# Delta-rule attention with two feed-forward blocks on eight cores: gates made per chunk, outputs scaled per token and projected one round late

## The chip, the cores and the metric

One Trainium2 chip, eight cores. Every core runs the same program on its own half of one of four sequences, with no traffic between cores. The time is that of the slowest core in device microseconds, as a median over runs.

## The reference

A two-layer model: layer 0 is gated delta-rule attention followed by a small mixture of experts (6, top 2), layer 1 the same attention in another weight layout followed by a feed-forward block whose weights are looked up in a 16-entry table. The part the change touches is the attention, here cut to what is computed per token `t` and head (16 key heads, 32 value heads, all of width 128):

```python
mixed = silu(causal_conv4(x @ W_qkv)); q, k, v = split(mixed)
beta = sigmoid(x @ W_b); g = -exp(A_log) * softplus(x @ W_a + dt_bias)
q = l2norm(q) * DK**-0.5; k = l2norm(k)
def step(S, inp):
    S = S * exp(gt); pred = einsum(kt, S)
    u = (vt - pred) * bt; S = S + outer(kt, u)
    return S, einsum(qt, S)
# layer 0: norm first, then the gate        # layer 1: gate first, then the norm
on = o * rsqrt(mean(o*o) + EPS) * silu(z)   # xg = o * silu(z); xg * rsqrt(mean(xg*xg) + EPS)
return on.reshape(B, T, 4096) @ W_out
```

with z = x @ W_z. All data is float32.

## The kernel before

Each layer is a **prologue** and a **loop**. The prologue normalizes x, makes all 16 keys (projection, convolution of four taps, silu), their products, and the q, v and z projections of the first four key heads. The loop then runs 16 **rounds** (`ITERS`): four groups G of four key heads (eight value heads, as two sets `g`), and in each group four chunks c of 128 tokens. In layer 1 only chunks 2 and 3 give outputs (`gives`, `out_at`), since the core needs only its window.

The order of work is written out by hand: each engine has its own `body(it, G, c)`, semaphores join them, and every engine works strictly in the order of its program.

A round `it` solves the triangular system of one chunk (L1406 `z32`, L1420 `dx`, L1430 and L1436, L1449 `x64`), applies the state (L1460 kS, L1466 qS), makes y (L1478), the state update and the outputs (L1486, L1491), turns and projects the outputs (L1510, L1519) and turns the next values (L1387). ScalarE moves results out of PSUM (L1584 after z32, L1567 the scaled values `vn`, L1605 and L1610 the last corner of X that L1460 waits for), VectorE makes the decay rows (L1706 diagonal, L1716 scan), masks, updates the state and adds outputs to x (L1819).

Into the first twelve rounds of a layer (G < 3) the **fill** is woven: head `a = it + 4` of the next group is projected by `heads.project` (L239), into two PSUM banks `pj` taken in turn. A projection of q or v is read by ScalarE (`begin_conv`, L248) and then by three VectorE instructions (`convolve`, L265), and only their end (`conved`) frees the bank; a projection of z is read once by ScalarE (`silu_z`, L278). The order before is `ORDER = (3, 0, 4, 1, 2)`: z of set 0, q, z of set 1, v0, v1. So q takes the bank between the two z, and the projection that has to wait for q's convolution is v0. z goes through HBM (`z_dram`) and comes back as `zT`.

The key norms are made anew in every round from squares on ScalarE (L1541), small VectorE steps and a power on GpSimd (L1842). The output norm is a factor `fac` (GpSimd, L1873) that VectorE applies to each 128x256 product while adding it to x (L1819, eight a round).

Of the kernel before, what the change touches and what calls it, by code (L numbers as in the profile page):

```python
# [34 lines left out]
PROJS = CONVS + GROUPS  # L35


ORDER = (3, 0, 4, 1, 2)
LAST_Z = 3
# [4 lines left out]
OUT_ORDER = (2, 3, 0, 1)  # L44
# [117 lines left out]
class AttentionTiles:  # L162
# [3 lines left out]
    def __init__(self, sb, m, L):  # L166
        self.w = sb("w", [P, WEIGHT_RING, KD, PROJS, P])
# [3 lines left out]
        self.z_out = sb("z_out", [P, GROUPS, SEQ])  # L171


class HeadProjections:
# [3 lines left out]
    def __init__(self, nc, m, L, d, tiles, sem, banks, first, held):  # L178
# [3 lines left out]
        self.q_all, self.v_all, self.z_out = tiles.q_all, tiles.v_all, tiles.z_out  # L182
# [3 lines left out]
        self.q_silu, self.v_silu, self.z_silu = sem("q_silu"), sem("v_silu"), sem("z_silu")  # L186
        self.z_stored = [sem(f"z_stored_g{g}") for g in range(GROUPS)]

    def made(self, a, t):

        return PROJS * (a - self.first) + ORDER.index(t)

    def bank(self, a, t):
        return self.banks[self.made(a, t) % len(self.banks)]
# [18 lines left out]
    def load_weights(self, sp, a):  # L213
        done = a - self.first - WEIGHT_RING
        if done >= 0:
            sp.wait_ge(self.proj_mm, PROJS * (done + 1))
        sp.dma_start(self.w[:, a % WEIGHT_RING, :, :, :], self.d[f"wx{self.L}"][a]).then_inc(self.w_in[a % WEIGHT_RING], 16)

    def store_gates(self, sp, a, g):
        G, b = divmod(a, LANE)  # L220
        sp.wait_ge(self.z_silu, GROUPS * (a - self.first) + g + 1)
        sp.dma_start(self.m.z_dram[self.L][G, self.out_at // P:, :, g, b, :].rearrange("c p n -> p c n"),
                     self.z_out[:, g, self.out_at:].rearrange("p (c n) -> p c n", n=P)).then_inc(self.z_stored[g], 16)

    def project(self, pe, a, t, k):

        if k == 0:
            if t == ORDER[0] and a - self.first >= self.held:
                pe.wait_ge(self.w_in[a % WEIGHT_RING], 16 * self.loads(a))

            if self.made(a, t) >= len(self.banks):
                r, n = divmod(self.made(a, t) - len(self.banks), PROJS)
                before = ORDER[n]
                if before < CONVS:
                    pe.wait_ge(self.conved, CONVS * r + before + 1)
                else:
                    pe.wait_ge(self.z_silu, GROUPS * r + before - CONVS + 1)
# [35 lines left out]
    def silu_z(self, act, a, g):  # L273
        act.wait_ge(self.proj_mm, self.made(a, CONVS + g) + 1)

        if a > self.first:
            act.wait_ge(self.z_stored[g], 16 * (a - self.first))
        self.nc.scalar.activation(self.z_out[:, g, self.out_at:], self.bank(a, CONVS + g)[:, 0:SEQ - self.out_at],  # L278
                                  ACT.Silu).then_inc(self.z_silu, 1)


def prologue(nc, m, L, d, tiles):
# [3 lines left out]
    PREP, LATE_PREP = 7, 5  # L286
# [11 lines left out]
    with ExitStack() as ctx:  # L298
# [12 lines left out]
        n2 = sb("lane_n2", [P, QUAD])  # L311
# [14 lines left out]
        spare_z = tiles.z_out[:, :, :].rearrange("p g n -> p (g n)")  # L326
# [13 lines left out]
        gains_t, beta_t = bk[0:VHEADS, 5, :], bk[0:VHEADS, 6, :]  # L340
        xnT = m.xT[:, :, HALO:]
        free_from = (0, 1, 4, 7) + ((2, 3, 5, 6) if L == 0 else (5, 2, 3, 6))
# [3 lines left out]
        joined, stats_ok, moments_ok, std_ok, rstd_ok, xn_ok = (sem(x) for x in (  # L346
            "lanes_joined", "ln_stats", "ln_moments", "ln_std", "ln_rstd", "xn_ok"))
# [5 lines left out]
        starts_ok, eps_ok, rest_ok, lanes_cleared = (sem(x) for x in (  # L353
            "starts_zeroed", "eps_ok", "rest_summed", "x_lanes_cleared"))
# [11 lines left out]
        t_out, tt_out, lk_out = sem("t_out"), sem("tt_out"), sem("lk_out")  # L366

# [45 lines left out]
        tile = lambda t: m.x[:, t, 0, :] if t < CHUNKS else x_rest[:, t - CHUNKS, :]  # L413
        with nc.Block() as block:
            @block.sync
            def _(sp):
# [56 lines left out]

                def store_late(G):
# [5 lines left out]
                if L == 0:  # L480
                    sp.dma_start(m.x[:, :, 0, :], d["x"].rearrange("t p d -> p t d")).then_inc(x_in, 16)
# [42 lines left out]
                else:  # L524
                    store_late(LATE[1])
                for a in range(LANE):
                    if a + WEIGHT_RING < LANE + HELD:
                        heads.load_weights(sp, a + WEIGHT_RING)
                    for g in range(GROUPS):
                        heads.store_gates(sp, a, g)  # L530
# [9 lines left out]
                for g in range(GROUPS):  # L540
                    sp.wait_ge(heads.z_stored[g], 16 * LANE)
# [10 lines left out]
            def _(pe):  # L552
# [104 lines left out]

                def lut_ffn():
# [34 lines left out]
                for a in range(LANE):  # L693
                    for t in ORDER:
# [11 lines left out]
            def _(act):  # L706
# [28 lines left out]
                def spread_gains(G):  # L735
# [3 lines left out]
                    if G >= 2:  # L739
                        act.wait_ge(prep, PREP * (G - 2) + 4)  # L740
# [63 lines left out]
                for a in range(LANE):  # L804
                    heads.silu_z(act, a, 0)
# [8 lines left out]
                    heads.silu_z(act, a, 1)  # L814
# [11 lines left out]
            def _(dve):  # L826
# [135 lines left out]
                def prepare(G):  # L962
# [8 lines left out]
                    nc.vector.tensor_scalar(n2[:, :], diagonal(Kk), NORM_EPS, None, ALU.add).then_inc(prep, 1)  # L971
                    dve.wait_ge(prep, before + 1)
                    nc.vector.reciprocal(rn2[:, :], n2[:, :]).then_inc(prep, 1)
# [1061 lines left out]
```

## Time and profile before

| | |
|---|---|
| median of 3 runs | 1202.79 us (1202.55, 1202.79, 1256.41) |
| profiled execution | 1191.33 us, span of its slowest core 1189.4 us |
| TensorE, VectorE, ScalarE, GpSimd busy | 83%, 75%, 59%, 38% of the span |
| granted TensorE clock of that core | 0.916 of full speed on average |
| layer 0: prologue, loop | 0 to 212 us, 212 to 657 us |
| layer 1: prologue, loop | 657 to 806 us, 806 to 1184 us |

The profiled execution is 11.5 us below the median; differences are read from its own time. A row of the timeline has the start, the duration, the engine, the line, what is written and read, the number of records, and in brackets the idle time before with what ended it. A float32 matmul leaves two records, so eight matmuls stand as x16.

### The profile page before, as it was taken

To read this page: it belongs to the slowest core of one execution; us is meant where nothing else is said; L and a number is where in the kernel's file an instruction comes from. 1 tells how busy PE (TensorE), PEld (TensorE's weight loads), DVE (VectorE), ACT (ScalarE), POOL (GpSimd) and SP (SyncE) were. 2 spreads that over 40 slices of the span, in tenths; PEclk is the share of its full clock that TensorE was granted. 3 is DMA by queue.
4 is the path that set the end of the run, shared out by engine and by line. 5 is a ranking of instruction groups with operands and counts; after the bars stand their busy time and mean duration, and the time that the engine had idled before them with its cause. 6 is when DMAs were issued, how large, how long until landed. Compare 5 with 4: busy or idle time off the path is not lost. (4 is left out here: it accounts for less than half of the span.)

```text
span 1189.4 us, 20857 instructions; the slowest of 8 cores (1172.6 to 1189.4 us)
## 1 busy us (share of the span) xinstructions
PE 990.7 (83%) x6852; PEld 731.2 (61%) x6852; DVE 893.8 (75%) x1835; ACT 698.8 (59%) x2125; POOL 457.1 (38%) x625
## 2 busy tenths in 40 slices
PE   4867985899989998998888477965899799899786
PEld 3444632577667766776787344733676677577675
DVE  5778996788788877887754768575888887788663
ACT  2547973666576667666644244245766757765742
POOL 1157002366077517641121106416624933851020
PEclk9888987999999999999788788887999999999888
DMA  8585245644573446343420458456564465434530
GB/s 218 120 235 150 94 139 119 192 121 129 156 211 113 110 140 216 99 131 95 129 80 22 154 147 224 116 160 183 151 202 135 120 192 170 120 100 125 149 101 10
DMA packets 197275, 165.87 MB, mean 139 GB/s; under 512 B 101584, under 2 KB 168016, under 8 KB 195792
## 3 DMA queue, kind: packets, MB, share of 16 engines
q1 hardware_dynamic: 180272, 156.14, 46.0%
q10 hardware_dynamic: 16896, 8.39, 2.5%
q8 instruction: 56, 0.92, 0.3%
q14 instruction: 51, 0.42, 0.1%
HBM read 119.54 MB, written 44.92 MB: 138 GB/s over the span
## 5 line engine op out<-in xcount | busy, mean ns | idle before, releaser
L239 PE MATMUL pj_l<-xT,w_l 128*128 128x512 f32 (+2 forms) x480 | 211.9, 565 | 2.2 <-DVE q_all_l L265 2.2
L1873 POOL TENSOR_TENSOR fac_l<-den_l,powers 128x4 f32<-128x4 f32 x48 | 48.0, 1007 | 223.5 <-DVE den_l L1809 223.1
L239 PEld LDWEIGHTS pj_l<-xT,w_l 128*128 128x128 f32 x480 | 85.8, 199 | 52.8 <-issue 43.2
L1077 POOL TENSOR_TENSOR late_t_l<-late_t_l,late_step_l 128x30 f32<-128x30 f32 (+9 forms) x180 | 111.7, 621 | 14.1
L265 DVE SCALAR_TENSOR_TENSOR v_all_l<-pj_l,taps_l,v_all_l 128x511 f32<-128x511 f32 x144 | 106.7, 743 | 9.5 <-ACT v_all_l L248 6.1
L1865 POOL TENSOR_TENSOR qd_l<-q_all_l,row_runs_l 128x512 f32<-128x512 f32 x40 | 52.0, 1321 | 153.7 <-PE kk_l L1373 153.6
L1075 POOL TENSOR_TENSOR late_step_l<-late_k,late_t_l 128x30 f32<-128x30 f32 (+9 forms) x180 | 103.4, 575 | 13.0
L1767 DVE TENSOR_SCALAR W_l<-gb_l 32x128 f32<-32x128 f32 x128 | 36.8, 287 | 74.1 <-PE gb_l L1420 71.1
L1519 PE MATMUL gb_l<-wo_l,gT_l 128*128 128x256 f32 x384 | 89.6, 383 | 2.1 <-ACT Z_l L1669 2.1
L1653 ACT ACTIVATE y_l<-gb_l 128x512 f32<-128x512 f32 x64 | 37.6, 597 | 90.3 <-PE gb_l L1478 90.2
L608 PE MATMUL bk_l<-xT,wk_l 128*128 128x512 f32 x128 | 73.7, 709 | 19.2 <-DVE keys_l L959 19.2
L959 DVE SCALAR_TENSOR_TENSOR keys_l<-bk_l,key_taps_l,keys_l 128x511 f32<-128x511 f32 (+2 forms) x96 | 71.2, 747 | 22.0 <-ACT keys_l L713 19.6
L1819 DVE SCALAR_TENSOR_TENSOR x<-gb_l,fac_l,x 128x256 f32<-128x256 f32 x192 | 77.4, 476 | 7.8 <-POOL fac_l L1873 6.7
L1716 DVE TENSOR_TENSOR_SCAN decay_l<-row_gains_l,diag_b_l 128x512 f32<-128x512 f32 x64 | 82.0, 1320 | 0.1
L1519 PEld LDWEIGHTS gb_l<-wo_l,gT_l 128*128 128x128 f32 x384 | 69.8, 190 | 14.8 <-ACT Z_l L1669 6.8
L1478 PE MATMUL gb_l<-vn_l,X_l 128*128 128x128 f32 x512 | 66.4, 284 | 8.4 <-ACT X_l L1610 5.5
L1567 ACT ACTIVATE vn_l<-kk_l,ncol_l 128x128 f32<-128x128 f32 x256 | 69.8, 399 | 0.0
L1478 PEld LDWEIGHTS gb_l<-vn_l,X_l 128*128 128x128 f32 x512 | 62.4, 198 | 12.0 <-issue 8.1
L1852 POOL TENSOR_SCALAR late_t_l<-late_k 128x1024 f32<-128x1024 f32 x6 | 22.3, 3724 | 121.5 <-POOLq L88 121.5
L239 PE MATMUL bk_l<-xT,w_l 128*128 128x512 f32 (+2 forms) x160 | 63.3, 556 | 5.9 <-ACT z_out_l L278 3.5
L1783 DVE SCALAR_TENSOR_TENSOR vn_l<-gb_l,run,vn_l 128x128 f32<-128x128 f32 x192 | 52.3, 343 | 20.2 <-PE gb_l L1460 20.2
L1669 ACT ACTIVATE Z_l<-gb_l 128x128 f32<-128x128 f32 x192 | 50.1, 292 | 27.0 <-PE gb_l L1510 27.0
(206 smaller groups left out, 2365.3 us busy)
## 6 DMA issues: line engine op xcount, KB each, us to landing
w_l<-in_wx SPq DMA_DIRECT2D x32, 640.0 KB, 5.6
row_gains_l<-rows_dram SPq DMA_DIRECT2D x32, 512.0 KB, 6.3
row_runs_l<-rows_dram SPq DMA_DIRECT2D x32, 512.0 KB, 7.6
zT_l<-z_dram SPq DMA_DIRECT2D x24, 512.0 KB, 6.0
k_dram<-keys_l ACTq DMA_DIRECT2D x32, 256.0 KB, 3.0
kk_dram<-key_kkS_l SPq DMA_DIRECT2D x32, 256.0 KB, 3.1
z_dram<-z_out_l SPq DMA_DIRECT2D x32, 256.0 KB, 2.6
kT_l<-k_dram SPq DMA_DIRECT2D x32, 256.0 KB, 2.9
```

The costliest lines, as they stand in the source:

```text
L239: ins = self.nc.tensor.matmul(self.bank(a, t)[:, 0:HALO + SEQ - at], self.w[:, a % WEIGHT_RING, k, t, :], self.m.xT[:, k, at:], start=(k = ...
L265: self.nc.vector.scalar_tensor_tensor(out, src, self.taps[:, a, t, i:i + 1], out, ALU.mult, ALU.add).then_inc(self.tap if i else self.conv ...
L608: ins = nc.tensor.matmul(pk[:, h % 2, :], wk[:, G, b, k, :], xnT[:, k, :], start=(k == 0), stop=(k == KD - 1))
L959: nc.vector.scalar_tensor_tensor(out, pk[:, h % 2, 0:SEQ - back], taps[:, h, i:i + 1], out, ALU.mult, ALU.add).then_inc(key_tap if i else ...
L1075: ops.tensor_tensor(prod, bcast(K[:, j, j + 1:], 2, j), bcast(t[:, j, 0:j], 1, below), ALU.mult).then_inc(solve, 1)
L1077: ops.tensor_tensor(t[:, j + 1:, 0:j], t[:, j + 1:, 0:j], prod, ALU.subtract).then_inc(solve, 1)
L1478: ins = nc.tensor.matmul(gb[:, 0, g, bank(b)], X[:, g, bank(b)], vn[:, g, bank(b)], start=True, stop=True)
L1519: ins = nc.tensor.matmul(gb[:, b // 2, g, (b % 2) * DIM:(b % 2 + 1) * DIM], gT[:, g, bank(b)], wo[:, b, g, :], start=True, stop=True)
L1567: ins = nc.scalar.activation(vn[:, g, bank(b)], kk[:, g, bank(b)], ACT.Copy, scale=ncol[:, b:b + 1])
L1716: nc.vector.tensor_tensor_scan(decay[:, g, :], gains[:, g, :], diag_b[:, g, :], 0.0, ALU.mult, ALU.add).then_inc(decay_ok, 1)
L1783: ins = nc.vector.scalar_tensor_tensor(vn[:, g, bank(b)], gb[:, 0, g, bank(b)], m.run[:, c, head:head + 1], vn[:, g, bank(b)], ALU.mult, A ...
L1819: nc.vector.scalar_tensor_tensor(xt, gb[:, b // 2, g, (b % 2) * DIM:(b % 2 + 1) * DIM], fac[:, g, b:b + 1], xt, ALU.mult, ALU.add).then_in ...
```

## The change

**Gates.** `z` is no longer projected per head over the whole sequence but per chunk, for all four heads of a set at once (`gates_of`), straight into the rounds where it is used: in layer 0 in all 16 rounds, in layer 1 in chunks 0 and 1 of each group (`makes_z`). Its weights `wz` come in one 1 MB load per group. The trip through `z_dram` is gone. The banks `pj` are still two, and the order in which they are taken is now the list `uses`.

**Outputs.** The output matmuls swap their operands, so that tokens lie on the partitions. ScalarE copies o (layer 0) or VectorE gates it (layer 1) into `o_tok`; squares are summed along the free axis (`square_outputs`), and ScalarE multiplies by the factor per token (`scale_outputs`). Then TensorE turns it (`turn_outputs`), it is gated (layer 0, VectorE) or copied (layer 1, ScalarE) into `gT`, and `project_out` sums all eight heads in one bank; VectorE adds once (`add_outputs`). From the factor on, all of this stands in the next round, for `p = it - 1`.

**Norms.** The key norms are computed once per layer: stored in the prologue, turned, and folded into `m.beta` and `m.ncol` (one power over 128x64 on GpSimd). ScalarE makes the diagonals, two rounds ahead.

**Smaller edits.** `m.x` has one lane instead of four, so the adds that join lanes go. The scaling of `wo` moves from chunk 0 to chunk 1.

```diff
-ORDER = (3, 0, 4, 1, 2)
...
+    def wait_for_bank(self, pe, a, t):
+        n = self.uses.index((a, t)) - len(self.banks)
+        if n >= 0:
+            b, u = self.uses[n]
+            if u in ("z0", "z1"):
+                pe.wait_ge(self.z_silu, self.z_made(b, int(u[1])) + 1)
+            else:
+                pe.wait_ge(self.conved, self.made(b, u) + 1)
...
+        uses = [(LANE, 0)]
+        for it in range(ITERS):
+            uses += [(it, "z0"), (it, "z1")] if makes_z(it) else []
+            uses += [(it + LANE, 1), (it + LANE, 2)] if it + LANE < KHEADS else []
+            uses += [(it + LANE + 1, 0)] if it + LANE + 1 < KHEADS else []
...
+                def gates_of(it, g):
+                    if (it, "z%d" % g) not in uses:
+                        return
...
+                    heads.wait_for_bank(pe, it, "z%d" % g)
+                    to = heads.bank(it, "z%d" % g)
+                    at = (c + out_at) * P + HALO
+                    for k in range(KD):
+                        if gate_first:
+                            ins = nc.tensor.matmul(to, m.xT[:, k, at:at + P], tiles.wz[:, k, g, :, :],
+                                                   start=(k == 0), stop=(k == KD - 1))
+                        else:
+                            for b in range(LANE):
+                                ins = nc.tensor.matmul(to[:, bank(b)], tiles.wz[:, k, g, b, :], m.xT[:, k, at:at + P],
+                                                       start=(k == 0 and b == 0), stop=(k == KD - 1), skip_group_check=True)
...
 (ScalarE, body)
                     copy_z32(it)
-                    if fill:
-                        heads.silu_z(act, a, 0)
+                    silu_z(it, 0)
                     scaled_values(it)
                     if fill:
                         heads.begin_conv(act, a, 0)
                     if not last:
-                        square_keys(it + 1)
-                    if fill:
-                        heads.silu_z(act, a, 1)
+                        copy_keys(it + 1)
+                    silu_z(it, 1)
...
                     copy_left(it)
+                    if p >= 0 and gives(p):
+                        scale_outputs(p)
                     if c > 0:
                         copy_corner(it)
...
+                    if gives(it):
+                        square_outputs(it)
...
+                    if it + 2 < ITERS:
+                        diagonals(it + 2)
...
+                def scale_outputs(p):
+                    for g in range(GROUPS):
+                        act.wait_ge(fac_ok[g], outs(p) + 1)
+                        for b in range(LANE):
+                            ins = nc.scalar.activation(o_tok[:, g, bank(b)], o_tok[:, g, bank(b)], ACT.Copy,
+                                                       scale=fac[:, g, b:b + 1])
...
+                def project_out(p):
...
+                    for g in range(GROUPS):
+                        for b in range(LANE):
+                            ins = nc.tensor.matmul(kk[:, 0, 0:DIM], gT[:, g, bank(b)], wo[:, b, g, :],
+                                                   start=(g == 0 and b == 0), stop=(g == GROUPS - 1 and b == LANE - 1))
...
+                def norm_columns():
+                    dve.wait_ge(n2_mm, 1)
...
+                pool.wait_ge(norms_ok, 1)
+                nc.gpsimd.tensor_tensor(m.ncol[:, :], key_n2[:, :, :, :].rearrange("p G b c -> p (G b c)"),
+                                        m.powers[:, 0, 0:1].to_broadcast([P, HGROUPS * LANE * CHUNKS]),
+                                        ALU.pow).then_inc(ncol_ok, 1)
```

TensorE in a fill round of layer 0 with c > 0, from z32 on. Before, the first L239 is q and the second is z of set 1, the third v0:

```order
L1406 MATMUL gb_l<-Te_l,ap_l 64x64 x8
L239 MATMUL pj_l<-xT,w_l 128x512 x2
L1420 MATMUL gb_l<-Z_l,Xd_l 64x64 x8
L1358 MATMUL kk_l<-eye,kT_l 128x128 x4
L239 MATMUL pj_l<-xT,w_l 128x512 x2
L1430 MATMUL gb_l<-eye,W_l 128x64 x8
L1436 MATMUL gb_l<-W_l,corner_a_l 64x64 x8
L1367 MATMUL kk_l<-eye,q_all_l 128x128 x4
L239 MATMUL pj_l<-xT,w_l 128x512 x2
```

TensorE at the same place now; L1418 is `gates_of`, sets 0 and 1:

```order
L1459 MATMUL gb_l<-Te_l,ap_l 64x64 x8
L1418 MATMUL pj_l<-xT,wz_l 128x128 x8
L1473 MATMUL gb_l<-Z_l,Xd_l 64x64 x8
L1368 MATMUL kk_l<-eye,kT_l 128x128 x4
L1418 MATMUL pj_l<-xT,wz_l 128x128 x8
L1486 MATMUL gb_l<-eye,W_l 128x64 x8
L1492 MATMUL gb_l<-W_l,corner_a_l 64x64 x8
L1377 MATMUL kk_l<-eye,q_all_l 128x128 x4
L236 MATMUL pj_l<-xT,w_l 128x512 x2
```

q (now L236) has moved to the end of the round before, and z of set 1 is the second user of `pj` after it.

ScalarE in the same round, from the copy after z32 (L1584) on, before:

```order
L1584 ACTIVATE Z_l<-gb_l 128x256
L278 ACTIVATE z_out_l<-pj_l 128x512
L1567 ACTIVATE vn_l<-kk_l,ncol_l 128x128 x8
L248 ACTIVATE q_all_l<-pj_l,taps_l 128x512
L1553 ACTIVATE ktok_l<-kk_l 128x512
...
L248 ACTIVATE v_all_l<-pj_l,taps_l 128x512
L1605 ACTIVATE X_l<-gb_l 64x8x64
L1610 ACTIVATE X_l<-gb_l 64x4x64 x2
```

And now, where L1642 is `scale_outputs`:

```order
L1665 ACTIVATE Z_l<-gb_l 128x256
L1625 ACTIVATE zT_l<-pj_l 128x512
L1601 ACTIVATE vn_l<-kk_l,ncol 128x128 x8
L245 ACTIVATE q_all_l<-pj_l,taps_l 128x512
L1584 ACTIVATE ktok_l<-kk_l 128x512
...
L245 ACTIVATE v_all_l<-pj_l,taps_l 128x512
L1686 ACTIVATE X_l<-gb_l 64x8x64
L1642 ACTIVATE o_tok_l<-o_tok_l,fac_l 128x128 x8
L1691 ACTIVATE X_l<-gb_l 64x4x64 x2
```

The silu ahead of the scaled values now reads a projection made in this round, and eight scalings stand ahead of the corner copy (now L1691).

## Rows read from the trace of the kernel before

**Rows 1.** Busy time of each engine in four stretches: both loops, their fill and last groups.

```profile
core 1: us, PE busy (x) PEld busy (x) DVE busy (x) ACT busy (x) POOL busy (x), PEclk, DMA share, GB/s
213.00:560.00 347.00, 330.81 (x2484) 241.69 (x2482) 279.41 (x592) 230.49 (x798) 170.62 (x225) 0.98 0.48 139
560.00:656.00 96.00, 83.00 (x729) 75.63 (x728) 58.51 (x148) 51.98 (x208) 18.94 (x17) 0.84 0.30 89
...
806.00:1070.00 264.00, 228.88 (x1923) 178.53 (x1924) 213.07 (x453) 174.23 (x573) 148.07 (x216) 0.96 0.52 152
1070.00:1172.00 102.00, 83.29 (x781) 73.07 (x780) 68.39 (x169) 57.14 (x216) 15.77 (x14) 0.88 0.39 110
```

**Rows 2.** Timeline of TensorE, layer 0, fill round with c = 2, and the next start.

```profile
270.26 0.69 PE L1406 MATMUL gb_l<-Te_l,ap_l 128*64 128x64 f32 x16
270.87 1.99 PE L239 MATMUL pj_l<-xT,w_l 128*128 128x512 f32 x4
272.79 0.68 PE L1420 MATMUL gb_l<-Z_l,Xd_l 64*64 64x64 f32 x16
273.40 0.66 PE L1358 MATMUL kk_l<-eye,kT_l 128*128 128x128 f32 x4
273.89 1.88 PE L239 MATMUL pj_l<-xT,w_l 128*128 128x512 f32 x4
...
277.20 1.95 PE L239 MATMUL pj_l<-xT,w_l 128*128 128x512 f32 x4
...
281.51 1.95 PE L1460 MATMUL gb_l<-S_l,kT_l 128*128 128x128 f32 x16
283.29 1.95 PE L1466 MATMUL gb_l<-qd_l,S_l 128*128 128x128 f32 x16
...
299.37 0.69 PE L1406 MATMUL gb_l<-Te_l,ap_l 128*64 128x64 f32 x16
```

**Rows 3.** Timeline of ScalarE around and in the same round.

```profile
267.42 2.47 ACT L1579 ACTIVATE ke_l<-ktok_l,decay_l 128x128 f32<-128x128 f32 x8
...
271.27 0.59 ACT L278 ACTIVATE z_out_l<-pj_l 128x512 f32<-128x512 f32 x1
271.75 2.18 ACT L1567 ACTIVATE vn_l<-kk_l,ncol_l 128x128 f32<-128x128 f32 x8
273.75 0.76 ACT L248 ACTIVATE q_all_l<-pj_l,taps_l 128x512 f32<-128x512 f32 x1
...
279.77 0.58 ACT L1605 ACTIVATE X_l<-gb_l 64x512 f32<-64x512 f32 x1
280.25 0.78 ACT L1610 ACTIVATE X_l<-gb_l 64x256 f32<-64x256 f32 x2
```

**Rows 4.** Timeline of VectorE in the same round.

```profile
273.52 1.24 DVE L1767 TENSOR_SCALAR W_l<-gb_l 32x128 f32<-32x128 f32 x4 [1.77 <-PE gb_l L1420]
274.79 2.31 DVE L265 SCALAR_TENSOR_TENSOR q_all_l<-pj_l,taps_l,q_all_l 128x511 f32<-128x511 f32 x3
```

**Rows 5.** Timeline of TensorE, layer 1 prologue: after a long wait, and later.

```profile
722.76 3.78 PE L608 MATMUL bk_l<-xT,wk_l 128*128 128x512 f32 x4 [5.04 <-DVE keys_l L959]
726.34 1.65 PE L619 MATMUL bk_l<-keys_l 128*128 128x128 f32 x8
727.82 1.88 PE L608 MATMUL bk_l<-xT,wk_l 128*128 128x512 f32 x4
```

**Rows 6.** Busy time by round, layer 1, second group: first and last of four.

```profile
910.40:930.20 19.80, 15.17 (x139) 10.88 (x138) 15.63 (x29) 15.47 (x43) 17.85 (x28) 1.00 0.66 194
...
981.10:1005.10 24.00, 22.98 (x193) 18.16 (x192) 19.06 (x45) 15.84 (x58) 4.41 (x4) 1.00 0.45 129
```

**Rows 7.** Timeline of VectorE at the edges: lane joins, prologue tail, loop start, last join.

```profile
186.03 2.32 DVE L265 SCALAR_TENSOR_TENSOR q_all_l<-bk_l,taps_l,q_all_l 128x511 f32<-128x511 f32 x3 [2.02 <-ACT q_all_l L248]
...
203.12 0.17 DVE L1691 TENSOR_SCALAR n_l<-ss_kq_l 128x4 f32<-128x4 f32 x1 [5.74 <-ACT kk_l L1541]
...
660.68 1.16 DVE L995 TENSOR_TENSOR x<-x 128x1024 f32<-128x1024 f32 x1
...
1186.15 0.69 DVE L1935 TENSOR_TENSOR x<-x 128x512 f32<-128x512 f32 x1
```

**Rows 8.** Groups of instructions by form: the power on GpSimd.

```profile
L1842 POOL TENSOR_TENSOR ncol_l<-n_l,powers 128x4 f32<-128x4 f32 x32 | 34.9, 1089 | 65.7 <-DVE n_l L1691 65.7
```

More of the change, by code:

```diff
@@ L1126, in delta_attention @@
         fac = sb("fac", [P, GROUPS, LANE])
+        out_at = out_from(L)
+        gives = lambda it: it < ITERS and it % CHUNKS >= out_at
+        makes_z = lambda it: it % CHUNKS < CHUNKS - out_at
+        uses = [(LANE, 0)]
[3 more added lines that the diff above has]
+            uses += [(it + LANE + 1, 0)] if it + LANE + 1 < KHEADS else []
         pj = ps("pj", [P, 2, SEQ])
-        heads = HeadProjections(nc, m, L, d, tiles, sem, [pj[:, i, :] for i in range(2)], first=LANE, held=HELD)
+        heads = HeadProjections(nc, m, L, d, tiles, sem, [pj[:, i, :] for i in range(2)], LANE, HELD, uses)
         kk = ps("kk", [P, 2, WIDE])
@@ L1339, in body @@
                         load_blocks(it + 1)
-                    if a < KHEADS:
-                        for g in range(GROUPS):
-                            heads.store_gates(sp, a, g)
+                    if not last and c == CHUNKS - 1:
+                        load_gate_weights(G + 1)
                     if not last:
@@ L1424, in body @@
                         keys_token_major(it + 1)
-                    fill(2)
+                    if makes_z(it):
+                        gates_of(it, 1)
+                    if outs(it) > 0 and gives(p):
+                        pe.wait_ge(evacuated[1], outs(it))
                     pe.wait_ge(w_blocks_in, 64 * (it + 1))
@@ L1469, in body @@
                         key_products(it + 1)
+                    if p >= 0 and gives(p):
+                        turn_outputs(p, 1)
                     for g in range(GROUPS):
@@ new lines, in silu_z @@
+                def silu_z(it, g):
+                    if (it, "z%d" % g) not in uses:
+                        return
+                    G, c = divmod(it, CHUNKS)
+                    act.wait_ge(heads.z_mm, heads.z_made(it, g) + 1)
+                    if gate_first and G > 0:
+                        act.wait_ge(gate_ok[g], (CHUNKS - out_at) * (G - 1) + c + 1)
+                    if not gate_first and it > 1:
+                        act.wait_ge(gate_ok[g], it - 1)
+                    nc.scalar.activation(zT[:, z_slot(it), g, :], heads.bank(it, "z%d" % g),
+                                         ACT.Silu).then_inc(heads.z_silu, 1)
@@ L1634, in body @@
                     copy_left(it)
+                    if p >= 0 and gives(p):
+                        scale_outputs(p)
                     if c > 0:
@@ L1776, in body @@
                         heads.convolve(dve, a, 1)
+                    if due and not gate_first:
+                        gate(p, 0)
                     if c > 0:
@@ L1786, in body @@
                             ins.then_inc(r_ok[g], 1)
+                    if due and not gate_first:
+                        gate(p, 1)
                     if not last:
@@ L1858, in body @@
                 def body(it, G, c):
-                    last = it == ITERS - 1
+                    if it > 0 and gives(it - 1):
+                        factors(it - 1)
                     late_columns(nc.gpsimd, pool, it)
```

477 lines of the change are left out of this document (236 added, 241 removed).

## Prediction

> **What bounds the kernel now.** First the table of busy time by stretch [rows 1]: in the twelve fill rounds of layer 0 TensorE is busy 331 of 347 us at a granted clock of 0.98, so there nothing but TensorE's own queue sets the pace. In the fill rounds of layer 1 it is busy 229 of 264 us, in the last groups 83 of 96 and 83 of 102 us, and there the clock is 0.84 and 0.88: waits, and matmuls at the lower of the two levels (1.2 instead of 2.4 GHz) behind them. VectorE is at 279 of 347 us at most, ScalarE at 230.
>
> Then one fill round of layer 0 in the timelines of three engines [rows 2 to 4], since what is gained or lost is decided by who is late there. It runs from 270.26 to 299.37, 29.1 us. The reader is to see one coincidence. VectorE ends the convolution of q at 277.10, and TensorE starts v0, the projection that waits for the bank of q, at 277.20. TensorE had just come there, so there is no slack: a later convolution, or an earlier place for what waits for it, is paid in full.
>
> **The change part by part.** TensorE's own work hardly changes. z for four heads is sixteen 128x128 matmuls a round in layer 0; eight such take 1.78 us from start to start (281.51 to 283.29 [rows 2]), so z costs 3.6 us in place of two projections of about 1.9, 0.2 us less, over twelve rounds **-2**. Projecting out is eight 128x256 matmuls as before, turning eight transposes as before.
>
> (1) *The bank of q.* By the list of uses, z of set 1 now takes the bank that q left, and stands right behind L1473 and L1368, where z of set 1 stood before with nothing but a silu to wait for. Let t0 be the start of z32. TensorE would be ready for it at t0+3.6 (273.89 - 270.26 [rows 2]). q's convolution comes later than before, because ScalarE's first silu now waits for z of set 0, which TensorE makes only after z32: that ends at t0 + 0.6 + 1.8 = t0+2.4, the silu starts at t0+2.6 instead of t0+1.0 (271.27 [rows 3]). Behind it in ScalarE's queue: silu 0.5 and scaled values 2.0 (starts 271.27, 271.75, 273.75), then the first tap of q, 0.76, to t0+5.9. VectorE has ended its W updates by t0+4.5 (274.76 [rows 4]) and convolves from t0+6.0 to t0+8.3. So z of set 1 starts at t0+8.35, TensorE stands 4.7 us, and everything of the round is queued behind it. That is certain in kind: bank, engine order and semaphores give it, and no other work of TensorE stands between. 12 x 4.7 = **+56**.
>
> (2) *Scaling ahead of the corner.* The row of L1579 has the same form as the new scalings (SBUF to SBUF, 128x128, factor per partition): 2.47 us for eight [rows 3]. They stand between L1605 and L1610. Counted from the end of v0: tap 0.6, left copy 0.5, scalings 2.45, corner 0.78, so kS may start at +4.4; TensorE has x64, v1 and one turn to do till +2.95. 1.5 us in each of nine rounds with c > 0, 13.5 in all; of the waits that stand there now, some 3.5 us go. **+10**. Squares of outputs (8), keys (8) and diagonals (8, 2.5 us) end about 2.2 us after the next t0, the copy after z32 then just makes the 2.4 us that set 0 covers: priced at nothing, 1 us a round (+16) if the squares from SBUF are slower than I take them.
>
> (3) *The clock.* After a wait of 5.04 us the next four records of 128x512 took 3.78 us, later ones 1.88 [rows 5]: with the next group about 2.5 us lost. The new stand of 4.7 us is broken by half a microsecond of L1368. Ends: 0, or 12 x 2.5 = 30 us. I take half, **+15**. A rule of the Trainium skill speaks here ("TensorE: Matmul & The Clock Gate", section "HAM oscillation — how this bites in real kernels"): a loop that lets TensorE wait once in each pass is throttled anew in each pass, and loses half of the throttled time. The row agrees for one wait; by the rule the term would be the upper end, a rival below.
>
> (4) *Last group of layer 0.* No fill, so no q bank; z of both sets stands in the gaps. By the same walk a round with c = 1 takes 27.5 us (19.3 of old matmuls, which is the 28.5 of the fill round without its five projections of 1.83, 3.6 of z, 1.0 for the keys behind the scaled values, 2.6 for the corner, 0.6 for the add, some 0.4 elsewhere) where the four rounds now average 24 [rows 1]. The last round's output is no longer beside other work: squares 2.4, factor 1.2, scaling 2.4 partly overlapped, two turns and gates 2.8, projection 3.6, about 11 us behind the last matmul instead of 6. **+14** (0 to 22).
>
> (5) *Layer 1, three groups.* The z wait is the same in kind in chunks 0 and 1: q is 256 wide, so 3.6 us. Against it, waits of 4 us in chunk 0 and 3 us in chunk 1 (19.8 us with TensorE 15.2 busy [rows 6]) partly go, as VectorE loses diagonals and products; chunk 2 hands its output work to chunk 3 and chunk 3 to chunk 0. My walk gives 26.6 + 24.8 + 23.3 + 24.2 = 98.9 us a group against 94.7 now (910.4 to 1005.1 [rows 6]): 13 for three, and 5 for the clock. **+18** (-15 to +35).
>
> (6) *Last group of layer 1*: z, turn and output in chunk 0, the tail of (4). **+15** (5 to 25).
>
> (7) *Edges.* Gone: three joins of 1.16 us ahead of layer 1 and three of 0.69 at the end [rows 7], 3.5 + 2; at the start of each loop VectorE need not wait for key squares (5.74 us idle there [rows 7]), 4 us each; convolutions in both prologues no longer wait for ScalarE behind stores of z (2.02 us once [rows 7]), 2.5 and 3.5. Sum -19.5. New: norm columns on VectorE, 1.7 us each, and behind the first of them the 128x64 power on GpSimd, whose end the barrier waits for. 128x4 takes 1.09 us [rows 8]; the price is between that and sixteen times that, 17 us; I take 7, low in the span because part of 1.09 is fixed, which shows as 5.6 more than VectorE's own tail in each layer. **-5** (-17 to +15).
>
> New loads (1 MB of z weights a group) are issued ten microseconds and more ahead and replace more traffic than they bring; output weights are loaded a round ahead of use. Both at nothing: SP's queue is idle enough in the busiest rounds, and if a load came late it would cost a few microseconds three times a layer.
>
> Sum: -2 + 56 + 10 + 15 + 14 + 18 + 15 - 5 = **+121 us** on the profiled execution of 1191.3, so 1312 there; that one lies 11.5 below the median of the runs, which makes **1324 us** as a median.
>
> **The rivals.** *Clock untouched*: the wait is broken up and the level stays at 2.4 GHz. For it: layer 1 ran at 1.00 in a round with 4.6 us idle [rows 6]. 1324 - 15 - 5, 1304. *Clock falls in every such round*: by mechanism (3), 18 rounds x 2.5 = 45 instead of 20, 1349; this is what the rule of the Trainium skill would give. *ScalarE late as well*: its load in a fill round goes from 18 to over 22 us; if squares and scalings take 0.4 instead of 0.3 us each, its tail is 2 us later and the copy after z32 holds `dx`: 24 rounds x 1.7, 1365. *Half the wait*: if the first taps of q were ready when TensorE comes, only VectorE's 2.3 us would be left, 2.4 less in 12 rounds and in six of layer 1, and no clock: 1324 - 43 - 20 = 1261.
>
> *Faster*: the other side is one mechanism, relief of VectorE. It loses 46 us of diagonals, 67 of output adds and the norm steps; if the waits for it in layer 1 and the last groups (35 + 19 us idle [rows 1]) go by half, that is -30 with the edges' -17, 1156. It decides only if the stand at the bank is under 47 / 18 = 2.6 us a round. Against: TensorE has 16 us of idle in 347 in layer 0, there is nothing to give back there, and rows 2 to 4 put the stand at 4.7. *Nothing measurable*: stand and relief cancel, 2.6 us a round, about 1205.
>
> **How the numbers follow.** Chances: forecast with the clock falling about half the time 0.36, clock untouched 0.20, clock in every round 0.18, ScalarE late 0.08, half the wait 0.07, nothing measurable 0.06, faster 0.05. A change under 2% can't be told from none here. Slower by over 2% (above 1227): 0.36 + 0.20 + 0.18 + 0.08 + 0.07 = 0.89; within: 0.06; faster: 0.05. The range 1252 to 1362 takes in the first three with the bounds of (4) to (7) and most of the next two.
>
> **What the profile of the changed kernel would show.** In layer 0's fill rounds: L1418's second group with 3 to 5 us idle before it, released by VectorE's q_all (L262 or near), and rounds of 33 to 37 us; L1520 waiting for ScalarE's X. Half-clock records behind the stand (3.6 us for eight 128x128 matmuls) settle (3). ScalarE's silu of set 0 starts 2.6 us after z32. GpSimd's power over 128x64 shows its price. In layer 1, chunk 0 is the longest round. The prediction is wrong if the second L1418 has no idle before it, if fill rounds stay at 29 us, or if the gain in layer 1 is over 30 us.

## The result, and the profile after

The changed kernel took 1362 us (1360.5 to 1366.1) where the kernel before took 1203 on the same chip: a ratio of 1.133 (95% interval 1.127 to 1.139). It is slower, as forecast, by more than forecast: 1324 was given, with a range that ended at 1362, and 1203 times the ratio is 1363. The profiled execution took 1361.6 us against 1191.3, 170 us more; the sum of the prediction said 121. The prediction added to its 1312 the 11.5 us by which the profiled execution of the kernel before lies below its median. The changed kernel shows no such distance (1361.6 in both), so the median makes the miss look like 38 us where the profile has 49. Executions in which the cores of one die ran at a lower clock are left out.

The page of after gives TensorE 1041.7 us of busy time (990.7 before) and a mean granted clock of 0.872 (0.916). The busy time by stretch, in the columns of [rows 1]: layer 0's fill rounds, its last group, layer 1's fill rounds, its last group.

```profile
217.40:656.90 439.50, 364.87 (x2757) 295.48 (x2756) 216.59 (x447) 270.03 (x876) 146.47 (x206) 0.87 0.30 85
656.90:777.40 120.50, 98.75 (x882) 89.05 (x880) 44.61 (x107) 72.93 (x259) 16.89 (x15) 0.93 0.16 45
936.40:1251.90 315.50, 261.54 (x2063) 190.16 (x2062) 195.68 (x401) 217.90 (x662) 122.14 (x190) 0.94 0.41 118
1251.90:1354.30 102.40, 79.85 (x661) 66.84 (x660) 36.65 (x92) 58.59 (x193) 10.10 (x9) 0.83 0.19 54
```

For layer 0 the first two lines of [rows 1] are the same stretches. For layer 1 they are not: those windows end at 1070 and 1172, while the fill rounds of before run from 817.3 to 1101.4 and its last group to 1182.1. Cut there, before reads:

```profile
817.30:1101.40 284.10, 252.80 (x2135) 198.10 (x2134) 232.74 (x503) 188.10 (x630) 146.12 (x210) 0.98 0.50 147
1101.40:1182.10 80.70, 64.43 (x621) 58.64 (x620) 47.32 (x121) 42.39 (x160) 12.78 (x11) 0.85 0.33 92
```

VectorE lost 63 us in the fill rounds of layer 0 and no stretch of the loops became shorter. TensorE stands 75 us there instead of 16, and is busy 34 us longer although its work is nearly the same, most of it because the granted clock fell from 0.98 to 0.87. In layer 1's three groups it stands 54 us instead of 31, and the clock fell from 0.98 to 0.94. By stage, from first z32 to first z32 or last matmul:

| stage | before | after | more | forecast |
|---|---|---|---|---|
| to the first z32 of layer 0 | 212.3 | 217.4 | 5.1 | part of (7) |
| twelve fill rounds, layer 0 | 347.7 | 439.5 | 91.8 | 79: (1) to (3), and z |
| its last group | 96.1 | 120.5 | 24.4 | 14: (4) |
| to the first z32 of layer 1 | 161.2 | 159.0 | -2.2 | part of (7) |
| three groups, layer 1 | 284.1 | 315.5 | 31.4 | 18: (5) |
| its last group | 80.7 | 102.4 | 21.7 | 15: (6) |
| behind the last matmul | 7.3 | 5.1 | -2.2 | part of (7) |

A fill round with c = 2, on TensorE, ScalarE and VectorE, as in [rows 2] to [rows 4]. TensorE first:

```profile
434.58 0.69 PE L1459 MATMUL gb_l<-Te_l,ap_l 128*64 128x64 f32 x16
435.19 2.05 PE L1418 MATMUL pj_l<-xT,wz_l 128*128 128x128 f32 x16
437.17 0.68 PE L1473 MATMUL gb_l<-Z_l,Xd_l 64*64 64x64 f32 x16
439.05 0.63 PE L1368 MATMUL kk_l<-eye,kT_l 128*128 128x128 f32 x4 [1.20 <-ACT vn_l L1601]
443.02 3.75 PE L1418 MATMUL pj_l<-xT,wz_l 128*128 128x128 f32 x16 [3.34 <-DVE q_all_l L262]
...
454.96 2.05 PE L1520 MATMUL gb_l<-S_l,kT_l 128*128 128x128 f32 x16 [1.12 <-ACT X_l L1691]
...
471.53 0.69 PE L1459 MATMUL gb_l<-Te_l,ap_l 128*64 128x64 f32 x16
```

ScalarE:

```profile
436.66 0.36 ACT L1665 ACTIVATE Z_l<-gb_l 128x256 f32<-128x256 f32 x1
437.28 0.60 ACT L1625 ACTIVATE zT_l<-pj_l 128x512 f32<-128x512 f32 x1 [0.26 <-PE pj_l L1418]
437.77 2.17 ACT L1601 ACTIVATE vn_l<-kk_l,ncol 128x128 f32<-128x128 f32 x8
439.77 0.75 ACT L245 ACTIVATE q_all_l<-pj_l,taps_l 128x512 f32<-128x512 f32 x1
...
451.80 2.44 ACT L1642 ACTIVATE o_tok_l<-o_tok_l,fac_l 128x128 f32<-128x128 f32 x8
454.14 0.77 ACT L1691 ACTIVATE X_l<-gb_l 64x256 f32<-64x256 f32 x2
```

VectorE:

```profile
440.55 2.32 DVE L262 SCALAR_TENSOR_TENSOR q_all_l<-pj_l,taps_l,q_all_l 128x511 f32<-128x511 f32 x3 [1.41 <-ACT q_all_l L245]
```

The reader can follow the walk of the prediction row by row: silu of set 0 at t0+2.7 (2.6 forecast), first tap of q at t0+5.2, convolution of q ended at t0+8.3, z of set 1 at t0+8.4 (8.35 forecast). Then comes what the prediction took only half of: z of set 1 takes 3.75 us where set 0 took 2.05, the lower clock. With c = 3 a second, older wait falls into that stretch (again TensorE):

```profile
479.96 3.75 PE L1418 MATMUL pj_l<-xT,wz_l 128*128 128x128 f32 x16 [3.33 <-DVE q_all_l L262]
...
486.77 1.12 PE L1377 MATMUL kk_l<-eye,q_all_l 128*128 128x128 f32 x4 [1.39 <-ACT q_all_l L268]
487.68 3.62 PE L236 MATMUL pj_l<-xT,w_l 128*128 128x512 f32 x4
...
492.28 3.78 PE L236 MATMUL pj_l<-xT,w_l 128*128 128x512 f32 x4
```

Here the projections run at the lower level as well, 3.6 us instead of 1.88, so the low stretch is 16 us long and the round 39.5 us instead of the 37.0 with c = 2. Layer 1's second group shows the same in rounds that have a z, and what became of the relief that (5) had counted on; chunk 0, then the ends of chunks 1 and 2:

```profile
1046.63 3.75 PE L1414 MATMUL pj_l<-wz_l,xT 128*128 128x512 f32 x4 [2.33 <-DVE q_all_l L262]
...
1058.88 0.63 PE L1428 MATMUL kk_l<-eye,o_tok_l 128*128 128x128 f32 x4 [1.60 <-ACT gT_l L1650]
...
1094.85 1.09 PE L1399 MATMUL kk_l<-eye,v_all_l 128*128 128x128 f32 x8 [1.75 <-DVE ap_l L1806]
...
1118.71 1.09 PE L1399 MATMUL kk_l<-eye,v_all_l 128*128 128x128 f32 x8 [2.24 <-DVE ap_l L1806]
```

The end of layer 0 (TensorE, behind the last products), and GpSimd's power at the end of layer 0's prologue with the first row of the loop behind the barrier:

```profile
761.45 3.62 PE L1439 MATMUL kk_l<-wo_l,gT_l 128*128 128x256 f32 x16
768.14 0.63 PE L1428 MATMUL kk_l<-eye,o_tok_l 128*128 128x128 f32 x4 [3.07 <-ACT o_tok_l L1642]
769.69 1.09 PE L1428 MATMUL kk_l<-eye,o_tok_l 128*128 128x128 f32 x4 [0.93 <-DVE gT_l L1837]
771.71 5.76 PE L1439 MATMUL kk_l<-wo_l,gT_l 128*128 128x256 f32 x16 [0.93 <-DVE gT_l L1837]
```

```profile
187.43 10.53 POOL L1076 TENSOR_TENSOR ncol<-key_n_l,powers 128x64 f32<-128x64 f32 x1 [78.75 <-DVE key_n_l L999]
199.44 3.69 POOL L1939 TENSOR_SCALAR late_t_l<-late_k 128x1024 f32<-128x1024 f32 x1 [1.48 <-POOLq L84]
```

### The profile page after: what moved, and what is told of

It is laid out like the page before. It is cut to its first block and busy times, and to the rows that moved or that the text cites. A ratio compares the mean times of both kernels' runs of the same rounds, so it can differ in the third digit from the quotient of the medians.

```text
span 1359.4 us, 21246 instructions; the slowest of 8 cores (1337.9 to 1359.4 us)
## 1 busy us (share of the span) xinstructions
PE 1041.7 (77%) x7174; PEld 785.3 (58%) x7174; DVE 762.2 (56%) x1513; ACT 807.2 (59%) x2317; POOL 424.6 (31%) x593
## 5 line engine op out<-in xcount | busy, mean ns | idle before, releaser
L236 PE MATMUL pj_l<-xT,w_l 128*128 128x512 f32 (+1 forms) x288 | 143.4, 623 | 1.2 <-DVE q_all_l L262 1.2
L1418 PE MATMUL pj_l<-xT,wz_l 128*128 128x128 f32 x512 | 85.7, 336 | 39.2 <-DVE q_all_l L262 39.2
L1418 PEld LDWEIGHTS pj_l<-xT,wz_l 128*128 128x128 f32 x512 | 79.0, 243 | 43.2 <-issue 28.3
L1625 ACT ACTIVATE zT_l<-pj_l 128x512 f32<-128x512 f32 x48 | 28.6, 596 | 117.6 <-PE pj_l L1418 79.5
L1439 PE MATMUL kk_l<-wo_l,gT_l 128*128 128x256 f32 x384 | 91.1, 392 | 1.7 <-DVE gT_l L1837 0.9
L1612 ACT ACTIVATE diag_b_l<-eye,beta 128x128 f32<-128x128 f32 x256 | 77.9, 387 | 23.2 <-PEq L84 23.2
L1439 PEld LDWEIGHTS kk_l<-wo_l,gT_l 128*128 128x128 f32 x384 | 74.1, 198 | 12.3 <-issue 2.4
L1368 PE MATMUL kk_l<-eye,kT_l 128*128 128x128 f32 x128 | 21.7, 295 | 76.8 <-DMA kT_l<-k_dram 50.6
L236 PEld LDWEIGHTS pj_l<-xT,w_l 128*128 128x128 f32 x288 | 55.0, 208 | 38.8 <-issue 33.4
L1520 PE MATMUL gb_l<-S_l,kT_l 128*128 128x128 f32 x384 | 57.4, 312 | 18.4 <-ACT X_l L1691 18.4
L1601 ACT ACTIVATE vn_l<-kk_l,ncol 128x128 f32<-128x128 f32 x256 | 69.0, 386 | 0.0
```

The source lines that it names most:

```text
L236: ins = self.nc.tensor.matmul(self.bank(a, t)[:, 0:HALO + SEQ - at], self.w[:, a % WEIGHT_RING, k, t, :], self.m.xT[:, k, at:], start=(k = ...
L1418: ins = nc.tensor.matmul(to[:, bank(b)], tiles.wz[:, k, g, b, :], m.xT[:, k, at:at + P], start=(k == 0 and b == 0), stop=(k == KD - 1), sk ...
L1439: ins = nc.tensor.matmul(kk[:, 0, 0:DIM], gT[:, g, bank(b)], wo[:, b, g, :], start=(g == 0 and b == 0), stop=(g == GROUPS - 1 and b == LAN ...
L1520: ins = nc.tensor.matmul(gb[:, 0, g, bank(b)], kT[:, it % 2, b, :], S[:, it % 2, g, bank(b)], start=True, stop=True)
L1601: ins = nc.scalar.activation(vn[:, g, bank(b)], kk[:, g, bank(b)], ACT.Copy, scale=m.ncol[:, n:n + 1])
L1612: ins = nc.scalar.activation(diag_b[:, g, bank(b)], eye, ACT.Copy, scale=m.beta[:, c, n:n + 1])
```

## The experiments

Ratios are against the kernel before, run beside each kernel on the same chip. The experiments' chips run the kernel before in 1187 to 1191 us, the first chip in 1203; the changed kernel took 1362 us on the first and 1366 on one of the others. So the ratio of its second run, 1.146, is the value that the others are set against. The first four edits below ran on another chip than that second run, so a difference of half a per cent between them and it is not sure.

**changed_again.** No edit.

> The changed kernel as it is, on the chip on which the next kernels run, so that their times can be set beside its own. All theories: a ratio near 1.133.

Ratio 1.146 (1.142 to 1.151), about 1364 us. The profile repeats the first within 3 us in every stage.

**q_conv_early.** The bank's release, nothing else:

```diff
 # ScalarE, body
                     scaled_values(it)
-                    if fill:
-                        heads.begin_conv(act, a, 0)
 ...
+                    if a + 1 < KHEADS:
+                        heads.begin_conv(act, a + 1, 0)
                     if it + 2 < ITERS:
                         diagonals(it + 2)
 # VectorE, body: convolve(dve, a, 0) goes, and at its end
+                    if a + 1 < KHEADS:
+                        heads.convolve(dve, a + 1, 0)
```

> The changed kernel with one edit: the convolution of q (its first tap on ScalarE, the other three on VectorE) is moved from behind the W updates and the scaled values to the end of the round before, right behind the round's last squares and scaled keys; nothing else moves. Theory 1 (the stand at q's bank and the lower clock behind it are most of the loss): the 3.3 us before z of set 1 go in twelve rounds of layer 0 (40 us) and 2.3 in six of layer 1 (14), and with them the half-clock stretch behind, 2 us in rounds with c of 0 to 2 and about 8 with c = 3 (42), some 10 in layer 1: 1362 - 105, about 1257 us, ratio 1.045. The 1.2 us before the keys' turn stay, since that one waits for the scaled values. Theory 2 (the wait only moves: ScalarE's tap ahead of the diagonals holds up the copy of z32): under 40 us are won, over 1320 us, and L1473 shows 1 to 2 us of idle in every round. Theory 3 (clock is not tied to this wait): 54 us are won, 1308.

Ratio 1.070 (1.066 to 1.074), 1270 us: some 93 us less than the changed kernel. The fill rounds of layer 0 take 369.3 us at a granted clock of 0.98, layer 1's three groups 294.4. TensorE in a fill round with c = 2:

```profile
405.89 0.68 PE L1473 MATMUL gb_l<-Z_l,Xd_l 64*64 64x64 f32 x16 [0.45 <-issue]
407.43 0.63 PE L1368 MATMUL kk_l<-eye,kT_l 128*128 128x128 f32 x4 [0.86 <-ACT vn_l L1601]
407.89 1.95 PE L1418 MATMUL pj_l<-xT,wz_l 128*128 128x128 f32 x16
```

Theory 1 stands: no wait at the bank, no low clock behind it, and of theory 2 only 0.45 us at L1473 in most of these rounds. The waits at the bank, 39 and 14 us, and the 37 us that the next experiment finds for the clock come to 90.

**stand_filled.** The stand stays, but TensorE is kept at work in it:

```diff
+                    def busy(n):
+                        for _ in range(n):
+                            nc.tensor.matmul(gb[:, 1, 1, 2 * P:], eye, m.xT[:, 0, 0:2 * P], start=True, stop=True)
 ...
                     ins.then_inc(dx_mm, 1)
+                    if fill_ahead:
+                        busy(2)
                     if not last:
                         keys_token_major(it + 1)
+                    if fill_ahead:
+                        busy(7)
                     if makes_z(it):
```

> The changed kernel with matmuls added that are of no use: two of 128x256 ahead of the turning of keys and seven behind it, in each round that has a z of set 1 and projections of the next group, into columns of PSUM that are idle there. They fill most of the time in which TensorE stands for q's bank, and the bank is waited for as before. Theory 1 (the stand costs its own length and then as much again by the clock): the stand keeps its length, the records behind it run at the full level (z of set 1 in 2.05 us instead of 3.75, projections in 1.88 instead of 3.6 in rounds with c = 3): 9 x 2 + 3 x 8 + 6 x 1.7 = 52 us less, 1310 us, ratio 1.09. Theory 2 (the clock is not set by this stand): no time is won, or a few us are lost, 1362 or more.

Ratio 1.119 (1.113 to 1.126), 1329 us: 35 us less, with 648 more instructions. The seven added matmuls behind the turning of keys (L1459 in this kernel; the two ahead of it take 1.13 us), what follows them in a round with c = 3 (t0 = 458.09), and the fill rounds as one stretch:

```profile
463.03 3.19 PE L1459 MATMUL gb_l<-xT,eye 128*128 128x256 f32 x14
466.52 2.02 PE L1418 MATMUL pj_l<-xT,wz_l 128*128 128x128 f32 x16 [0.31 <-DVE q_all_l L262]
...
470.94 0.66 PE L1377 MATMUL kk_l<-eye,q_all_l 128*128 128x128 f32 x4 [1.39 <-ACT q_all_l L268]
471.43 1.88 PE L236 MATMUL pj_l<-xT,w_l 128*128 128x512 f32 x4
```

```profile
217.30:627.20 409.90, 380.62 (x2973) 309.44 (x2972) 217.13 (x447) 270.40 (x877) 146.85 (x206) 0.98 0.32 91
```

z of set 1 still starts at t0+8.43, as in after, so the bank is as late as it was; but it runs at full clock, and so does all behind it, also behind the 1.39 us at L1377. 29.6 us are won in layer 0's fill rounds, 7.0 in layer 1's groups. This is the price of the clock behind this stand by itself, less than the 52 expected and more than the prediction's 15 + 5.

**norms_early.** In the prologue `turn_norms` and `norm_columns` move from head 3 to head 1 (`if a == LANE - 1` becomes `if a == 1`).

> The changed kernel with the key norms turned ahead of the projections of head 1 instead of head 3, and their columns made on VectorE behind head 1's convolutions, so that GpSimd's power over 128x64 (10.5 us in the profile) runs beside projections and convolutions. Theory 1 (that power holds the barrier at the end of both prologues, 9.5 us behind VectorE's last): 19 us less, 1343 us. Theory 2 (the first loads of the loop would be late anyway): under 6 us less, and the wait for kT at the start of the loop grows by what was won.

Ratio 1.138 (1.134 to 1.142), 1352 us: 12 us less, between the theories, and the two intervals touch. Where the edit stands, the profile has most of the gain: layer 1 starts its loop 8.3 us sooner, as theory 1 said, layer 0 only 0.9: the power is done, yet the barrier opens where it did, and kT comes at 205.03 as before (205.49). What holds that barrier stays open. TensorE's first rows of both loops, whose wait was 27.18 us and 23.43 in after:

```profile
205.03 1.11 PE L1368 MATMUL kk_l<-eye,kT_l 128*128 128x128 f32 x4 [15.88 <-DMA kT_l<-k_dram]
...
916.25 1.11 PE L1368 MATMUL kk_l<-eye,kT_l 128*128 128x128 f32 x4 [14.69 <-DMA kT_l<-k_dram]
```

**diag_moved.** `diagonals(it + 2)` stands ahead of the copies of y instead of at the end of ScalarE's round.

> The changed kernel with the diagonals of the second next round moved on ScalarE from the end of the round to the place ahead of the copies of y, where ScalarE idles 3.8 us; nothing else moves. Theory 1 (ScalarE's tail at the end of a round costs only where TensorE shows a wait there, 3.3 us in the second round): 3 to 8 us less, 1354 to 1359 us. Theory 2 (it holds up the copy after z32, scaled values and q's first tap in every round with c of 1 and 3): 12 rounds x 1.5, about 20 us less, 1342. Theory 3: ahead of y it is in the way, in rounds with the scaling of output weights above all: slower by 0.5 x 6.

Ratio 1.165 (1.161 to 1.169), 1383 us: 19 us more. Theory 3 holds in its sign; it gave 3 us, in rounds with the scaling of output weights above all. ScalarE in layer 1's chunk 1, then TensorE there and in chunk 3, where it waits for y and falls to the lower clock:

```profile
1103.35 2.44 ACT L1612 ACTIVATE diag_b_l<-eye,beta 128x128 f32<-128x128 f32 x8
1105.69 1.06 ACT L1741 ACTIVATE y_l<-gb_l 128x512 f32<-128x512 f32 x2
```

```profile
1106.32 3.67 PE L1548 MATMUL gb_l<-y_l,ke_l 128*128 128x128 f32 x16 [2.29 <-ACT y_l L1741]
...
1156.56 2.80 PE L1553 MATMUL gb_l<-y_l,ap_l 128*128 128x128 f32 x16 [2.23 <-ACT y_l L1741]
```

Nearly all of it is lost in layer 1's three groups, 335.2 us instead of 315.5, and there in their chunks 0 and 3 (in the second group from 29.3 to 31.4 us and from 25.9 to 29.9). Chunk 1, which has the scaling of the weights, grows by 0.4 us only: there the wait for y takes the place of the 1.75 us for ap.

**q_early_values_first and q_early_turn_later.** Each adds one edit to q_conv_early. The first swaps `silu_z(it, 0)` and `scaled_values(it)`. The second, on TensorE and ScalarE (and on VectorE `gate(p, 0)` behind the updates of vn, `gate(p, 1)` behind the last convolution):

```diff
-                        turn_outputs(p, 0)          # ahead of the products with S
 ...
+                    turn_first()                    # behind them
                     if not last and gives(it + 1):
                         key_products(it + 1)
-                        turn_outputs(p, 1)          # now behind the products with vn
 # ScalarE
-                        scale_outputs(p)
                     if c > 0:
                         copy_corner(it)
+                    if p >= 0 and gives(p):
+                        scale_outputs(p)
```

> q_conv_early with one more edit: on ScalarE the scaled values come ahead of the silu of set 0, as before the change there was nothing of z there. Theory 1 (the 0.9 to 1.2 us in which TensorE waits for vn ahead of the keys' turn in each of 22 rounds with a z is that silu and the copy's lateness): 0.5 to 0.7 us a round, 12 to 15 us less than q_conv_early, ratio 1.058. Theory 2 (the copy of z32 behind the diagonals sets it, the silu is hidden): under 4 us.

> q_conv_early with one more edit: the scalings of outputs come behind the corner on ScalarE in rounds with c > 0, the first turn of outputs behind the products with S on TensorE, the second behind the products with vn, the gates on VectorE behind the updates of vn and the last convolution. Theory 1 (the scalings ahead of the corner hold L1520 for 1.1 us a round, and 1.1 more ahead of the turn in the last group): 9 x 1.1 in the fill rounds of layer 0, 3 x (2 and some 2 of lower clock) in its last group, 3 to 6 in layer 1: 20 us less than q_conv_early, ratio 1.053. Theory 2 (they then hold up the queries' squares and the copies of y by as much): no gain, ratio 1.07 or more, with a new wait at L1383 or L1548.

Values first: 1.052 (1.047 to 1.056), 20 us less than q_conv_early, more than theory 1 gave, since rounds of layer 1 and of the last groups gain too. Turns later: 1.041 (1.035 to 1.047), 32 us less; the fill rounds with c = 1 and 2 go from 31.2 to 29.6 us, the last group's from 30.4 to 26.4, where the waits of 1.1 and 0.7 us around the scaling were followed by matmuls at the lower clock (L1520 took 3.78 us, then). This edit moves the scalings, the turns and the gates together, so their shares are not known.

**combined.** Both, and norms_early.

> The three edits of q_early_values_first and q_early_turn_later together with the key norms turned early. If the parts add up: 1.070 - 0.012 - 0.017 - 0.008 = 1.033 against the kernel before, about 1225 us. If the parts share one wait (ScalarE's queue): 1.045 to 1.06. A version that beats the kernel before would need 40 us more and is not expected of these edits.

Ratio 1.013 (1.009 to 1.017). The parts add up better than expected: 0.018, 0.029 and 0.008 off 1.070 leave 1.015.

**combined_diag and combined_masks.** In the first, `diagonals(it + 1, [0])` stands behind `copy_keys(it + 1)` and `diagonals(it + 1, [1])` behind the silu of q. In the second, layer 1's `masked_blocks` and `masked_queries` come ahead of `convolve(dve, a, 2)`.

> combined with one more edit: on ScalarE the diagonals of the next round are made in the round itself, those of set 0 behind the copy of keys, those of set 1 behind the silu of q, where ScalarE waited about 1.1 us each time, instead of at the end of the round before. Theory 1 (what is left in the rounds of layer 0 is ScalarE's lateness at their start: 0.46 us at L1473, 0.38 at L1368, 3.9 once): 0.5 to 0.8 us in each of 25 rounds and 3 once, 15 to 20 us less, ratio 0.998 to 1.002. Theory 2 (the pieces hold up the copies to X and the taps, as the diagonals ahead of y did): no gain, 1.013 or more.

> combined_diag with one more edit, in layer 1 alone: VectorE makes the masked blocks and queries of the next round ahead of the last convolution instead of behind it. Theory 1 (TensorE's waits of 1.7 to 2.9 us for ap ahead of the values' turn, twice in a group, are that convolution): 6 to 10 us less than combined_diag, ratio 0.990 to 0.995, faster than the kernel before. Theory 2 (the bank of the last projection is then what comes late): no gain.

1.021 (1.018 to 1.024) and 1.018 (1.016 to 1.021). The first gains where theory 1 looked: the fill rounds of layer 0 take 334.6 us in place of 346.4, and loses as theory 2 said, 6 us from there to layer 1's first z32 and 13 in layer 1's groups. The second was expected to beat the kernel before and wins some 3 us on the first: in layer 1 the rounds with c = 1 lose the wait for ap (24.7 to 19.9 us in the second group), and those with c = 2, where L1473 now waits 1.69 us for the copy of z32, grow (25.3 to 28.1).

**best_diag_layer0 and best_masks_layer1.** The split of the diagonals only in layer 0's fill rounds, then with the masks.

> combined with the diagonals split as in combined_diag, but only in the fill rounds of layer 0; in its last group and in layer 1 they stay at the end of a round. By the stage times of the two (fill rounds 346 and 335 us, last group to the end of layer 1's start 262 and 268, layer 1's groups 278 and 291) the split pays in the first and costs in the others: combined less 12 us, ratio 1.003, 0.998 to 1.008. If the split costs elsewhere than where it stands (VectorE's rows later, the loop's tail), the ratio stays at 1.013.

> best_diag_layer0 with layer 1's masked blocks and queries ahead of the last convolution on VectorE, as in combined_masks. If the 2.2 us a group won there hold with the diagonals at their old place: 5 to 8 us less, ratio 0.994 to 0.999, as fast as the kernel before or a little faster. If they only made good what the split had cost: no difference.

1.006 (1.003 to 1.008) and 1.015 (1.012 to 1.018). The first is the fastest form of the change that was found, 8 us slower than the kernel before, a difference of 0.6%; its fill rounds in layer 0 take 338.2 us, 9.5 less than before the change, and layer 1's three groups 279.9, 4 less; its last groups take longer. The second falls back: VectorE's masks come sooner, but in each of the three rounds with c = 2 behind them the copy of z32 is late, and these take 28 to 31 us instead of 24 to 25 (TensorE):

```profile
963.99 0.68 PE L1473 MATMUL gb_l<-Z_l,Xd_l 64*64 64x64 f32 x16 [4.02 <-ACT Z_l L1669]
```

## Why the prediction was right in kind and short in size

**(1) The bank of q: right, in place and size.** Twelve waits at L1418 sum to 39.1 us and twelve at L1368 for vn to 13.6, 52.7 against 56; taking the wait away gave 93 us with its clock.

**z's own matmuls: wrong in sign, small.** Sixteen records of set 0 take 1.98 us from start to start (435.19 to 437.17), not the 1.78 that the forecast took from L1460; set 1 at full clock takes 1.88 (407.89 to 409.77 in q_conv_early). Two projections took 3.74 in the round of [rows 2], so z costs 0.1 to 0.2 us a round more: +1 to +3 instead of -2.

**(2) Scaling ahead of the corner: right in place, too large in layer 0, and too narrow.** L1520 waits 1.12 us in each of six rounds with c = 1 or 2; with c = 3 the lower clock hides it. That is 6.7 us where nine waits of 1.5 were forecast, and 4 us of older waits went: net 2, 10 forecast. But with the bank's wait gone it stands in the rounds with c = 3 too, and it counts outside these rounds: moving scalings, turns and gates won 17 us in the fill rounds of layer 0, 8 in the last group and 11 in layer 1's three groups, where it stood in no term.

**(3) The clock: this step failed.** I took half of 12 x 2.5 us for the chance that half a microsecond of L1368 breaks the wait up. It does not: every one of the twelve stands is followed by a low stretch, some 1.7 us in z alone, and with c = 3 it runs on through the old wait for q. Filled stands give 30 us here and 7 in layer 1, where the terms said 15 and 5. The rival at 0.18, a fall in every such round, is what came; it priced the eighteen rounds at 45 us, and they cost 37. A rule of the Trainium skill ("TensorE: Matmul & The Clock Gate", section "HAM oscillation — how this bites in real kernels") says that a loop with one wait a pass is throttled in each pass. The trace agrees: twelve of twelve rounds in layer 0, and in layer 1's six rounds z of set 1 took 2.5 to 3.75 us against 2.0 for set 0. Not every wait does it: in q_conv_early layer 0's fill rounds keep a clock of 0.98 with waits of 0.9 to 1.2 us at L1368 in each and at L1520 in most.

With one wait of 3.3 us at L1473 in the second round, which stood in no term, this accounts for layer 0's fill rounds: 53, 30, 2, 2 and 3 us, 90 of 92.

**(4), (6) The last groups: mis-sized.** 24 and 22 us instead of 14 and 15. In layer 0 the last round takes 14 of the 24 us more: 15.9 us stand behind its last product (761.45 to 777.4), where 11 was forecast and 5.0 stood before. The projection of the round before stands first there, then the chain of the last output, with waits of 3.07, 0.93 and 0.93 us and eight 128x256 matmuls at the lower clock, 5.76 us instead of 3.62. The round with c = 1 took 28.0 us (27.5 forecast). In layer 1 it is again 14 us in the last round, and 9 in chunk 0.

**(5) Layer 1: the relief came in part and was spent elsewhere.** The stand came (13.8 us in six rounds at L1414, and 7.0 at L1368). In chunk 0 the 4 us of waits went in the second and third group, which had been for ScalarE; 1.60 for `gT` came. In chunk 1 the wait for ap fell only from 2.2 to 3.0 us to 1.75 to 1.90, and one of 2.24 came at the end of chunk 2, where none had been: L1399 waits 12.1 us for ap in all, where it had waited 7.7 (the same transpose, L1387 before). VectorE lost work, but stands behind TensorE: in chunk 1 its convolutions of v begin 15.0 us into the round instead of 10.9. That these hold up ap is shown by combined_masks, in which ap goes ahead of the last of them and the wait of chunk 1 goes, but for 0.90 us in the third group. 31 us instead of 18. The 35 of 264 us idle at a clock of 0.96 in the prediction's table do not belong to these groups, as said above; they stood 31 of 284 us at 0.98.

**(7) The edges: +1 instead of -5.** The power over 128x64 takes 10.5 us where I took 7, and stands 9.5 us behind VectorE's last row. GpSimd's 128x4 power takes 1.01 to 1.09 us, so it grows by some 0.16 us a column.

The sum is thus short by 13, 10, 13, 7 and 6 us in the rows of the table, 49 together; (1) and (2), 3 and 8 us too large, hide part of what (3) missed. (3), (4), (5) and (6) came out near, at or beyond the upper end of the ranges that the prediction gave them, and it had taken a value near the middle each time. The second failing is common to (3), (4) and (5): a wait on TensorE was priced at its length, and the 2 to 5 us lost behind it at half of that. That ScalarE would be late as well (rival, 0.08) was seen once in the fill rounds, the 3.3 us of the second round.

## What to carry to other kernels

When a new use takes a slot in a ring of two banks, look at what released the slot and who stands on that engine ahead of the release: the cure here was to move the release, one tap and three convolution steps, into the round before, worth 93 of 174 us. Price a wait of TensorE that recurs each round (3.3 us here, 2.3 in layer 1, each behind one of 1.2) at its length plus the slower matmuls behind it, and look for a later wait in the same stretch. An engine that is relieved of work gives nothing back while it waits for the engine that bounds.

## What the runs showed of the hardware that was not expected

Useless matmuls paid: 4.3 us of them (1.13 and 3.19) in a stand left in place kept the granted clock at 0.98 instead of 0.87 in layer 0's twelve rounds, and saved 35 us in the whole kernel. A wait of 1.39 us behind full-clock work was followed by matmuls at full speed (0.66 and 1.88 us), the same wait behind a low stretch was followed by another 9 us of it. GpSimd's power is dear by the column, 1.01 us for 4 and 10.53 for 64, where its product over 128x512 takes 1.3.
